# Moving the second input tile's load behind the eleventh weight store, and dropping one wait, in a fused attention and feed-forward kernel

**Trace summary.** How to read it: one execution, slowest core, us unless ns; L and a number is a source line. 1 busy time by engine, 2 the same in 40 slices (tenths; PEclk the granted TensorE clock), 3 DMA queues, 4 the chain that set the end, 5 groups by cost and what they waited for, 6 DMA issues and landing times.

```text
span 3199.7 us, 29663 instructions; the slowest of 8 cores (3173.7 to 3199.7 us)
## 1 busy us (share of the span) xinstructions
PE 2392.9 (75%) x9856; PEld 871.3 (27%) x9856; DVE 1527.5 (48%) x1827; ACT 594.3 (19%) x1124; POOL 133.0 (4%) x244
## 2 busy tenths in 40 slices
PE   1000487997969786988969786978879886988795
PEld 0000122342224222432234222432234222432242
DVE  2011198225942388226832596227832595229812
ACT  1111301212030302212030302111130303130110
POOL 1111001000000001000000001000100001000100
PEclk8555698998979898998979897999989998999898
DMA  6698503123042403132133303140213303230312
GB/s 201 194 289 257 170 17 119 54 91 106 6 147 79 137 1 118 61 114 75 48 106 97 119 1 119 65 155 32 85 69 98 118 1 119 84 120 21 119 61 69
DMA packets 118896, 315.14 MB, mean 98 GB/s; under 512 B 14224, under 2 KB 23472, under 8 KB 118624
## 3 DMA queue, kind: packets, MB, share of 16 engines
q1 hardware_dynamic: 93024, 201.37, 19.8%
q0 software_dynamic: 25728, 111.89, 10.4%
HBM read 271.26 MB, written 41.94 MB: 98 GB/s over the span
## 4 chain that ended last, share of the span: by engine, by line
PE 53%; DVE 18%; DMA 11%; issue 9%; ACT 8%; SPq 0%; POOL 0%; DVEq 0%; ACTq 0%; POOLq 0%
DVE pbf L646 12%; PE ps L823 10%; PE ps L850 10%; PE ps L789 10%; PE ps L536 9%; ACT ebc L324 5%; PE ps L492 3%; PE ps L630 2%; PE ps L441 2%; PE ps L726 2%; DVE xmbuf L315 2%; PE ps L658 2%; DMA wg_s<-aoT 2%; DMA wu_s<-aoT 2%; DMA wd_s<-aoT 2%
## 5 line engine op out<-in xcount | busy, mean ns | idle before, releaser
L646 DVE TENSOR_TENSOR pbf<-ps,vcmp 128x1024 bf16<-128x1024 f32 x512 | 582.0, 1216 | 14.2 <-PE ps L630 13.0
L522 DVE TENSOR_TENSOR pbf<-qfm,kdup 128x1024 bf16<-128x1024 bf16 x512 | 311.9, 686 | 268.0 <-ACT kdup L501 208.6
L832 DVE SCALAR_TENSOR_TENSOR hbuf<-ps,hbuf 128x512 bf16<-128x512 f32 x192 | 132.8, 692 | 528.9 <-PE ps L823 528.9
L441 PE MATMUL ps<-xlnT,wring 128*128 128x512 bf16 x512 | 131.3, 418 | 333.2 <-ACT qfm L450 277.3
L850 PE MATMUL ps<-wring,hbuf 128*128 128x512 bf16 x1536 | 334.1, 379 | 3.3 <-DVE hbuf L832 3.3
L630 PE MATMUL ps<-atts,c_selc 128*128 128x512 bf16 x1024 | 318.6, 395 | 11.8 <-DVE pbf L646 5.5
L658 PE MATMUL ps<-pbf,c_idstk 128*64 128x512 bf16 x1024 | 318.0, 395 | 2.1 <-DVE pbf L646 2.1
L324 ACT ACTIVATE ebc<-xmbuf 128x1024 bf16<-128x1024 f32 x128 | 135.2, 1057 | 966.6 <-DVE xmbuf L315 959.3
L536 PE MATMUL ps<-pbf,c_credc 128*128 128x512 bf16 x1024 | 296.7, 377 | 4.6
L789 PE MATMUL ps<-xlnT,wring 128*128 128x512 bf16 x768 | 200.2, 429 | 65.3 <-ACT hbuf L800 54.9
L850 PEld LDWEIGHTS ps<-wring,hbuf 128*128 128x128 bf16 x1536 | 149.7, 98 | 186.4 <-issue 7.0
(11 more groups left out here) (99 smaller groups left out, 2009.4 us busy)
## 6 DMA issues: line engine op xcount, KB each, us to landing
wring<-wd_s SPq DMA_DIRECT2D x192, 256.0 KB, 2.8
wring<-wg_s SPq DMA_DIRECT2D x64, 384.0 KB, 9.8
wring<-wu_s SPq DMA_DIRECT2D x64, 384.0 KB, 6.4
wring<-wq_s SPq DMA_DIRECT2D x64, 256.0 KB, 2.6
wring<-wo_s SPq DMA_DIRECT2D x64, 256.0 KB, 5.2
kdup<-wg_s POOLq DMA_DIRECT2D x40, 384.0 KB, 6.6
hbuf<-wg_r SPq DMA_DIRECT2D x16, 768.0 KB, 6.5
hbuf<-wu_r SPq DMA_DIRECT2D x16, 768.0 KB, 6.6
```

Of the source, the lines that this page charges most:

```text
L441: e.matmul(o, l[:, m_ * 128:(m_ + 1) * 128], xlnT.ap()[:, k_, :], start=(k_ == 0), stop=(k_ == 7)),
L522: v.tensor_tensor(o, a, b2, ALU.mult),
L646: v.tensor_tensor(o, a, b2, ALU.mult),
L832: v.scalar_tensor_tensor(o, i, QSCALE, i1, ALU.mult, ALU.mult),
```

**Starting point.**

| | before |
|---|---|
| time, median of 3 runs | 3198.3 us (3197.92 to 3202.81) |
| the profiled execution's own time | 3201.21 us |
| span of the profiled execution, slowest core (core 1) | 3199.7 us |
| spans of all cores | 3173.7 to 3199.7 us |
| PE / DVE / ACT busy, share of the span | 75% / 48% / 19% |
| mean DMA rate over the span | 98 GB/s |
| chain that ended last, by engine | PE 53%, DVE 18%, DMA 11%, issue 9%, ACT 8% |

**Task.**

```python
def reference(x, Wq, bq, Wdown, bdown, Wup, bup, Wout, bout, w_gate, w_up, w_down):
    # attention across the 16 heads of one token
    def attn(x):
        q  = x @ Wq + bq
        kv = (x @ Wdown + bdown) @ Wup + bup
        q  = q.reshape(B, T, 16, 64)
        k, v = jnp.split(kv.reshape(B, T, 16, 128), 2, axis=-1)
        q, k = apply_rope(q), apply_rope(k)
        att = softmax(jnp.einsum('bthd,btgd->bthg', q, k) / jnp.sqrt(64.0))
        out = jnp.einsum('bthg,btgd->bthd', att, v).reshape(B, T, 1024)
        return out @ Wout + bout
    # feed-forward on int32 weights, scale 1/127, hidden size 3072
    def ffn(x):
        h = silu(x @ dequant(w_gate).T) * (x @ dequant(w_up).T)
        return h @ dequant(w_down).T
    x = x + layernorm(attn(layernorm(x)))
    x = x + layernorm(ffn(layernorm(x)))
    return x                      # x: (4, 8192, 1024) float32
```

**Change tried.** Tile 1's input load is no longer issued right after tile 0's, but after the eleventh chunk's store on the same queue (GpSimd's), in program order. The wait of load 30, the first int32 chunk, for cast 29, the last float32 one, is removed; load 30 then waits only for cast 26, which frees its place, as every other load does.

```diff
         emit_xin(0)
-        if n_tiles > 1:
-            emit_xin(1)
...
         cast_ms = [None] * 4
         outdma_ms = [None, None]
-        _fp32_cast_done = [None]
...
                 dam = [("W10", 16)] if (i == 16 and not stop_after) else []
-                if i == 30 and not stop_after:
-                    dam = [_fp32_cast_done[0]]
                 ld = E("SP", lambda g, s=src, d=cin_v: g.dma_start(d, s),
                        waits=[cast_ms[lpar]] + dam, inc="C%d" % lpar, amt=16)
...
                 cast_ms[lpar] = cast
-                if i == 29:
-                    _fp32_cast_done[0] = cast
                 od = E("GP", lambda g, s=cout_v, d=dst: g.dma_start(d, s),
                        waits=[cast], inc="O%d" % opar, amt=16)
                 outdma_ms[opar] = od
                 scratch_ready[(tag, idx)] = od
+                if i == 10 and n_tiles > 1:
+                    emit_xin(1)
                 if i == 10 and not stop_after:
```

**Estimate beforehand.** The prediction took transfers to bound the opening weight conversion, and summed -2.6 (start), +3 (middle) and -4.5 us (dropped wait) to about -4 us, from 3198.3 to 3194.5 us; range 3187 to 3203 us.

**Effect.** Run time went up by 1.6%.

The changed kernel takes 1.016 times the time of the kernel before (95% interval 1.0140 to 1.0179), which on 3198.3 us is about 51 us more: slower, and far outside the range. Some executions have one half of the chip slowed by a lower granted clock (down to 0.79, against 0.86 to 0.88); ratios and times compared here leave those out, except that the trace of the kernel before with casts 30 and 31 together is of one and is read only up to 360 us. The executions of the changed kernel differ among themselves: in the six compared, of 3240.61 to 3258.86 us, one to six of the eight cores took more than 3225 us, while the kernel before took 3195.84 to 3204.58 us.

The account below looks back on a forecast made before the run.

Parts of the forecast that it names:

- the prediction's first step: Opening stretch, where weights are converted and transfers set the end: what is won or lost moves the end one for one.
- the third term: Dropped wait of load 30: filling 136 to 155.4 us to 312 GB/s saves 6.6 us; with shared bandwidth, about -4.5 us.
- The first term: Start, first input tile landing at 28.0 us: taking out tile 1's 0.8 MB is worth about -2.6 us.
- The second term: Middle, near 79 us: tile 1's 2.1 MB puts 6.7 us of transfer ahead of the twelfth store; estimated +3 us.

**Why the prediction was wrong.**

The forecast was a sum of three small terms, -2.6, +3 and -4.5 us, to 3194.5 us. Measured was 1.016 times before (1.0140 to 1.0179), about +51 us.

**The main cause.** Without the wait of load 30 for cast 29, the weight conversion stays in lockstep on most cores: ScalarE's odd cast and VectorE's next even one start together. Each engine's cast waits for the store of its own chunk before; when the two fall together, both stores and both loads go out together, a store takes 8.4 us to land instead of 6.6, and the DMA engines are nearly idle during the next two casts (34 GB/s in such a gap of 2 us, 266 GB/s outside it). A pair of gate chunks then takes 10.2 to 11.2 us instead of 8.4 to 8.9, and the last cast of the slowest core starts at 413.2 us instead of 359.3. Behind it the two kernels take the same, 2842.6 and 2840.4 us, so the prediction's first step, that what is lost in this stretch moves the end one for one, held. One run from either side shows that it is the mode and not the wait as such. Delaying VectorE once, by 4.68 us, in the changed kernel brought the casts out of lockstep and the time to 1.0031 times before (1.0018 to 1.0044). Letting casts 31 and 32 start together once, in the kernel before, with its wait kept, put all cores of the trace into lockstep and the time to 3246.74 and 3248.91 us beside 3203.36.

**What holds it.** GpSimd's queue issues the stores in order, so the even chunk's store can't pass that of the odd chunk ahead. A delay of 4.44 us on ScalarE, the engine whose store is first, left or put all cores in lockstep: VectorE's finished chunk waited from 164.27 to 168.65 us for its place in the queue, and the time was 1.0209 times before. Casts 30 and 31 started together, on the other hand, were 3.2 us apart two pairs later, at 1.0018 times before. So one of the two coincidences holds itself and the other dissolves.

**What the wait did.** In the kernel before, on core 1, the last float32 casts were together; then load 30 and load 31 went out only after cast 29 and landed one after the other, so that casts 30 and 31 started 2.84 us apart (timeline of before):
```profile
140.34 1.04 ACT L279 CAST aoT<-hbuf 128x1024 bf16<-128x1024 f32 x1 [4.55 <-DMA wo_s<-aoT]
140.93 0.69 DVE L276 CAST aoT<-hbuf 128x1024 bf16<-128x1024 f32 x1 [4.86 <-DMA wo_s<-aoT]
...
144.40 1.04 ACT L279 CAST aoT<-hbuf 128x1024 bf16<-128x1024 f32 x1 [3.01 <-DMA wo_s<-aoT]
...
152.54 0.96 DVE L276 CAST aoT<-hbuf 128x1536 bf16<-128x1536 int32 x1 [10.92 <-DMA hbuf<-wg_r]
155.38 1.47 ACT L279 CAST aoT<-hbuf 128x1536 bf16<-128x1536 int32 x1 [9.94 <-DMA hbuf<-wg_r]
```
The 2.84 us are not what mattered, since with casts 30 and 31 started together the kernel still ran in turns. What the wait broke is the coincidence that holds itself, of the odd cast with the next even one: cast 30 started 8.14 us after cast 29 here (144.40 to 152.54), and 5.6 to 8.3 us after it on all cores of before, against 0.4 to 0.7 us on the seven cores of after that were in lockstep. The stall of 9.35 us that the prediction meant to win back was what started the 56 int32 chunks in turns.

**The step that failed** is the third term: the dropped wait was costed as bytes moved into two poor stretches, up to 312 GB/s, with the chunks behind unchanged. With the wait alone dropped the kernel took 3236.74 us in the one execution that can be compared, beside a median of 3200.24 us before: some 36 us lost where 4.5 were to be won. The arithmetic of the stall may have been fair where lockstep stayed out. On the two cores of its trace whose casts stayed widest apart, cast 29 to the last cast took 205.4 and 206.8 us, beside 212.6 and 212.9 us on the same cores before; counted from cast 15, which takes in what the earlier load cost the last float32 chunks, 0.5 and 5.6 us were saved. With one trace of each, how much the wait itself was worth stays open. But the stall was read as a wait inside a steady stream, and the stream had two speeds. The rows to see it were there: the same kernel moved 197 and 159 GB/s in the last float32 chunks (100 to 136 and 136 to 145.9 us) and 291 to 312 in the gate chunks (155.4 to 224 us), and the pairs of stores of the former were issued together. The chunks of the two stretches differ in size, but the cores of before can be compared on the same chunks: the three in lockstep took 48.4 to 50.6 us from cast 15 to cast 29, the other five 40.5 to 43.4.

**The first term**, -2.6 us for taking tile 1's bytes out of the start, was too large. The layer norm that waits for the first input tile began at 28.0 to 28.4 us (medians of the cores) in the four traces with tile 1 issued at the start, and at 27.3 to 27.5 us in the four with it moved: about 0.8 us on average, 0.6 between the kernels before and after. The bytes were counted too high as well: by 28 us the slowest core had moved 7.6 MB before and 7.0 MB after (28 us at 271 and 251 GB/s), which leaves 0.6 MB to tile 1 and not 0.8. And the DMA engines' share in 8 to 28 us fell from 1.00 to 0.84, so most of these bytes had used time that tile 0 could not use. The Trainium skill, "DMA: Bandwidth & Descriptors", section "Two DMAs through the same engine are not ordered", says that within one queue of a DMA engine descriptors start in order. By that, tile 1, issued behind tile 0 in one queue, could not start ahead of it; that tile 0 came less than 1 us earlier without it agrees.

**The second term**, +3 us for tile 1's bytes behind the eleventh store, was too small and had the wrong way in it. With the load alone moved the kernel took 1.0017 times before (1.0006 to 1.0028), about 5 us; in the whole change cast 15 came 7 us later. On the slowest cores the twelfth store was not held up (4.30 us of waiting, 4.94 before). The small weight loads were, which shared the engines with tile 1: 6.68 us of waiting for them instead of 3.19. The Trainium skill, the same page, section "Queues, rings and completion order", says that each DMA engine takes turns between the queues that have work; the loads' longer wait beside another queue's 2.1 MB agrees.

**The two parts work together.** The load moved alone costs about 5 us, since the wait restarts the ring. The wait dropped alone gave 3236.74 us in one run, with only one core in lockstep to the last pairs. Both together kept six cores of the trace so until the last pairs. In the float32 chunks, where lockstep begins, 5 to 7 cores were in it in the four traces with the load moved, and 3, 3, 3 and 6 in the four with it at the start. That the moved load brings more cores into lockstep is likely from this but not shown, and by what way is open; that it delays the loads of chunks 11 to 15 and shifts the casts is seen.

**What to carry to other kernels.**

A ring in which two engines take turns and share one in-order queue can run at two speeds with the same instructions; a wait that looks like a plain stall may be what sets the phase. Before taking such a wait out, look at the transfers in steps shorter than one round (idle steps at a steady beat, stores issued in pairs) and at the offset between the two engines, and compare cores: one core at another speed with the same program is the sign. Here a delay of the engine whose store stands second in the queue ended lockstep, and one of the first did not.

**What was not expected of the hardware.**

- Stores took longer to land while fewer bytes moved: 8.4 us at 222 GB/s on average in lockstep, 6.6 us at 283 GB/s in turns (384 KB each, 166 to 246 us). The gate loads, issued just ahead of them, landed sooner: 4.8 us instead of 6.1.
- Lockstep lasted: on six cores of the changed kernel from chunk 17 or before to the last pairs, more than 250 us, on core 2 up to about chunk 45, on core 3 not at all in the int32 chunks, with the same program.
